# Seven products for eight in the down stage, and finished tiles normalised on ScalarE

## The diff under test

In the down stage two token tiles (128 tokens each) form a pair. The hidden dimension is cut in two halves of 12 chunks and the output in two halves of 512, so a pair is a 2 x 2 x 2 block product. It is formed with seven block products of 12 matmuls each in place of eight. For this, VectorE makes five sums of hidden blocks per pair (`h_sum`), two blocks of wd are changed in place once during the quads (`wd_in_place`), and three sums of wd blocks are made in each half (`wd_sum`), in the room of the gate and up weights. Partial results are copied out of PSUM by ScalarE (`m3_copy`, `down_corner`, `down_z`) and combined by VectorE (`down_pre`, `down_final`). The banks of two pairs alternate.

The normalising of 14 of the 16 finished tiles moves from VectorE to ScalarE: -mean, -mean/std and one pass with scale and bias. The work of tiles 11 to 15 on x1 is placed in other quads, two loads of wd come earlier, and the loads and sums of weights for quads 12 and 13 wait for products of pair 3. The sums of tokens for the second half go to x1n. The diff, cut to its core:

```diff
-HO = tuple(range(0, 11)) + tuple(range(12, 23)) + (11, 23)
+NK = HCN // 2
+DN_BANKS = ((6, 7, 4, 5), (2, 3, 0, 1))
...
     wslot = [at16("t_w0", o_w, 7168), at16("t_w1", o_w + 14336, 7168)]
     slab = at16("t_slab", o_w, 16 * 1024)
-    o_t = o_w + 28672
+    tf = at16("t_tf", o_w, 3 * NK * TG).rearrange("p (s c f) -> p s c f", c=NK, f=TG)
+    o_s = o_w + 28672
+    sg = [at32(f"t_sg{i}", o_s + 2048 * i, TG) for i in range(4)]
+    wo = at16("t_wo", o_s + 4096, NCH * D)
...
+            elif j in (NQ, NQ + 1):
+                e.wait_ge(s_dn, 7 * 3 + (4, 6)[j - NQ])
...
-            if j in (4, 6, 8, 10):
-                rstd_pool(10 + j // 2)
+            if j in (3, 4, 5, 6):
+                rstd_pool(9 + j)
             if j in (2, 3):
                 wd_load(j)
-            elif j in (11, 12):
-                wd_load(j - 11)
+            elif j in (7, 8):
+                wd_load(j - 7)
...
                               start=(opens and kk == 0), stop=(kk == 3), skip_group_check=True)
             mm.then_inc(s_gu, 1)
+
+        def down_product(bank, left, right, opens):
+            for c in range(NK):
+                yield c
+                mm = e.matmul(pb[bank], left[:, c], right[:, c], start=(opens and c == 0), stop=(c == NK - 1),
+                              skip_group_check=True)
+            mm.then_inc(s_dn, 1)
+
+        def down_pair(pair):
+            hh, first, second = pair // 4, pair % 4 == 0, pair % 4 == 1
+            a, b, cc, d = DN_BANKS[pair % 2]
+            done = 4 * NQ * (hh + 1)
+            if first:
+                e.wait_ge(s_silu, done)
+                e.wait_ge(s_wp, 6)
+                e.wait_ge(s_h, done - 4)
+            elif second:
+                e.wait_ge(s_cp, done)
+                e.wait_ge(s_h, done)
+            else:
+                e.wait_ge(s_y2, 4 * (pair - 2) + 1)
+                e.wait_ge(s_pc, 2 * (pair - 2) + 1)
+            for c in down_product(a, h_block(pair, 0, 0), w_block(0, 1), True):
+                if first and c == NK - 1:
+                    e.wait_ge(s_h, done - 1)
+            if not first and not second:
+                e.wait_ge(s_y2, 4 * (pair - 2) + 2)
+                e.wait_ge(s_pc, 2 * (pair - 2) + 2)
+            for c in down_product(b, h_block(pair, 1, 1), w_block(1, 0), True):
+                pass
+            e.wait_ge(s_hp, 5 * pair + 2)
+            e.wait_ge(s_p3, pair + 1)
+            for c in down_product(a, h_block(pair, 0, 1), w_block(1, 1), False):
+                pass
+            e.wait_ge(s_hp, 5 * pair + 5)
+            e.wait_ge(s_dw, pair + 1)
+            e.wait_ge(s_tf, 9 * hh + 3)
+            for c in down_product(cc, h_slot(pair, "s1"), tf[:, 0], False):
+                pass
+            for c in down_product(b, h_block(pair, 1, 0), w_block(0, 0), False):
+                pass
+            e.wait_ge(s_zd, pair + 1)
+            for c in down_product(cc, h_slot(pair, "s7"), tf[:, 1], False):
+                if first and c % 4 == 0:
+                    e.wait_ge(s_tf, 9 * hh + 4 + c // 4)
+            for c in down_product(d, h_slot(pair, "s6"), tf[:, 2], False):
+                if first and c % 4 == 0:
+                    e.wait_ge(s_tf, 9 * hh + 7 + c // 4)
 
         def quad(j):
             hh, q = j // NQ, j % NQ
             if q == 0:
                 e.wait_ge(s_x1D, 128 * (hh + 1))
                 if hh == 1:
...
@@ -467,26 +552,8 @@
         for hh in range(2):
...
+            for pair in range(4 * hh, 4 * hh + 4):
+                down_pair(pair)
...
         def silu(j, i, bank):
             if j > 0:
                 e.wait_ge(s_h, 4 * (j - 1) + i + 1)
+            if j == NQ:
+                e.wait_ge(s_dn, 7 * 4)
             e.activation(out=sg[i], in_=pb[bank], func=AF.Silu, bias=0.0, scale=S_DEQ).then_inc(s_silu, 1)
+
+        def y_norm_act(t):
+            L = NT + t
+            i = L % 2
+            n = 2 * (t - t // 8)
+            e.activation(out=nm[:, i:i + 1], in_=mv[:, 2 * i:2 * i + 1], func=AF.Copy,
+                         bias=0.0, scale=-1.0).then_inc(s_nm, 1)
+            e.wait_ge(s_nm, n + 1)
+            e.wait_ge(s_rs, 2 * L + 2)
+            e.activation(out=nm[:, 2 + i:3 + i], in_=nm[:, i:i + 1], func=AF.Copy,
+                         bias=0.0, scale=rs[:, i:i + 1]).then_inc(s_nm, 1)
+            e.wait_ge(s_nm, n + 2)
+            e.activation(out=ybt(L), in_=ybt(L), func=AF.Identity, bias=nm[:, 2 + i:3 + i],
+                         scale=rs[:, i:i + 1]).then_inc(s_yn, 1)
+
+        def m3_copy(pair):
+            t = 2 * pair
+            e.wait_ge(s_dn, 7 * pair + 1)
+            if pair % 4 == 0:
+                e.wait_ge(s_h, 4 * NQ * (pair // 4 + 1))
+            if t >= NY:
+                e.wait_ge(s_yst[(NT + t) % NY], 16 * (t // NY))
+            e.activation(out=ybt(NT + t)[:, 0:TG], in_=pb[DN_BANKS[pair % 2][0]], func=AF.Copy,
+                         bias=0.0, scale=1.0).then_inc(s_p3, 1)
+
+        def down_corner(pair, i):
+            t = 2 * pair + i
+            e.wait_ge(s_dn, 7 * pair + (3, 5)[i])
+            if i == 0:
+                e.wait_ge(s_dw, pair + 1)
+            elif t >= NY:
+                e.wait_ge(s_yst[(NT + t) % NY], 16 * (t // NY))
+            e.activation(out=ybt(NT + t)[:, TG * i:TG * (i + 1)], in_=pb[DN_BANKS[pair % 2][i]], func=AF.Copy,
+                         bias=0.0, scale=1.0).then_inc(s_pc, 1)
+
+        def down_z(pair):
+            cc, d = DN_BANKS[pair % 2][2:4]
+            e.wait_ge(s_dn, 7 * pair + 4)
+            if pair % 4 == 1:
+                e.wait_ge(s_h, 4 * NQ * (pair // 4 + 1))
+            elif pair % 4 >= 2:
+                e.wait_ge(s_y2, 4 * (pair - 2) + 4)
+            e.activation(out=pb[d], in_=pb[cc], func=AF.Copy, bias=0.0, scale=1.0).then_inc(s_zd, 1)
...
-            for tt in range(8):
-                if NT + 8 * hh + tt != NT + 7:
-                    rstd(NT + 8 * hh + tt)
+            for pair in range(4 * hh, 4 * hh + 4):
+                m3_copy(pair)
+                down_corner(pair, 0)
+                down_z(pair)
+                down_corner(pair, 1)
+                rstd(NT + 2 * pair)
+                y_norm_act(2 * pair)
+                if pair != 3:
+                    rstd(NT + 2 * pair + 1)
+                    if pair != 7:
+                        y_norm_act(2 * pair + 1)
...
         def bn_join(L):
-            e.wait_ge(s_bn, 2 * L + 2)
+            e.wait_ge(s_bn, 2 * L + (3 if L >= NT and L % 2 == 0 else 2))
+            if L >= NT + 2:
+                e.wait_ge(s_yn, L - NT - 1)
             e.bn_aggr(out=mv[:, 2 * (L % 2):2 * (L % 2 + 1)], in_=bst[:, 12 * (L % 2):12 * (L % 2 + 1)]).then_inc(s_ag, 1)
...
+        def wd_in_place(i):
+            c = slice(4 * (i % 3), 4 * (i % 3) + 4)
+            e.wait_ge(s_wd, 64)
+            out, b = ((w_block(0, 1), w_block(1, 1)), (w_block(1, 0), w_block(0, 0)))[i // 3]
+            e.tensor_tensor(out=out[:, c], in0=out[:, c], in1=b[:, c], op=ALU.subtract).then_inc(s_wp, 1)
+
+        def wd_sum(hh, s, i):
+            c = slice(4 * i, 4 * i + 4)
+            if s == 0:
+                e.wait_ge(s_wd, 64)
+                e.wait_ge(s_gu, _gu_done(NQ * (hh + 1) - 2, "N6u"))
+                a, b = w_block(0, 0), w_block(1, 1)
+            else:
+                e.wait_ge(s_gu, _gu_done(NQ * (hh + 1) - 1, "N6u"))
+                e.wait_ge(s_h, 4 * NQ * (hh + 1))
+                e.wait_ge(s_wp, 6)
+                e.wait_ge(s_tf, 9 * hh + i + 1)
+                a, b = (w_block(1, 0), w_block(0, 1))[s - 1], tf[:, 0]
+            e.tensor_tensor(out=tf[:, s, c], in0=a[:, c], in1=b[:, c], op=ALU.add).then_inc(s_tf, 1)
+
+        def h_sum(pair, i):
+            hh = pair // 4
+            n = 5 * pair
+            if pair % 4 == 0:
+                e.wait_ge(s_gu, _gu_done(NQ * (hh + 1) - 1, "N6u"))
+                e.wait_ge(s_h, 4 * NQ * (hh + 1) - 1)
+                if pair > 0:
+                    e.wait_ge(s_dn, 7 * pair)
+            else:
+                e.wait_ge(s_h, 4 * NQ * (hh + 1))
+                e.wait_ge(s_dn, 7 * (pair - 1) + (0, 0, 4, 4, 6)[i])
+            if i in (1, 3):
+                e.wait_ge(s_hp, n + i)
+            blocks = {(r, k): h_block(pair, r, k) for r in range(2) for k in range(2)}
+            out, a, b = ((h_slot(pair, "s7"), blocks[0, 1], blocks[1, 1]), (blocks[0, 1], blocks[0, 1], blocks[0, 0]),
+                         (h_slot(pair, "s6"), blocks[1, 0], blocks[0, 0]), (blocks[1, 0], blocks[1, 0], blocks[1, 1]),
+                         (h_slot(pair, "s1"), blocks[0, 0], blocks[1, 1]))[i]
+            e.tensor_tensor(out=out, in0=a, in1=b, op=ALU.subtract if i in (0, 2) else ALU.add).then_inc(s_hp, 1)
+
+        def down_pre(pair):
+            a, b, cc, d = DN_BANKS[pair % 2]
+            e.wait_ge(s_dn, 7 * pair + 2)
+            e.wait_ge(s_p3, pair + 1)
+            if pair % 4 == 0:
+                e.wait_ge(s_silu, 4 * NQ * (pair // 4 + 1))
```

(215 more changed lines are left out.)

## The computation

```python
x = layernorm(x + attn(x))            # [2, 8192, 1024] f32
#   attn: q, v = x @ Wq.T, x @ Wv.T; 3-level Haar transform along the tokens;
#   coefficients multiplied with weights; inverse transform; @ W_out.T
gate, up = x @ wg.T, x @ wu.T         # hidden 3072, int weights / 127
h = silu(gate) * up
x = layernorm(x + h @ wd.T)           # down: 3072 -> 1024, int weights / 127
```

## The kernel as it stood

| | before |
|---|---|
| time, median of 3 runs | 660.46 us (660.23 to 661.14) |
| profiled execution | 660.55 us |
| its span, slowest core | 659.0 us (cores 655.5 to 659.0) |
| TensorE (PE) busy | 632.0 us, 96% |
| VectorE (DVE) busy | 416.1 us, 63% |
| ScalarE (ACT) busy | 230.6 us, 35% |
| granted TensorE clock | 0.996 to 0.999 of full |

### Its profile

The page is one execution under the profiler, slowest core; times in us unless marked ns, Lnnn a source line. Parts: engine busy times, 40 slices in busy tenths (PEclk is TensorE's granted clock), DMA queues, the critical chain, the costliest instruction groups (busy, mean ns, idle before and its releaser), DMA issues.

```text
span 659.0 us, 9737 instructions; the slowest of 8 cores (655.5 to 659.0 us)
## 1 busy us (share of the span) xinstructions
PE 632.0 (96%) x2949; PEld 290.9 (44%) x3008; DVE 416.1 (63%) x696; ACT 230.6 (35%) x508; POOL 65.8 (10%) x127
## 2 busy tenths in 40 slices
PE   1799999999999999999999999999999999999996
PEld 1445444444444444444444444444444444444442
DVE  1345455677897888888753545587877778433333
ACT  2435423223015555555541000165555554310000
POOL 6910000300001011011110000000001000000000
PEclk9999999999999999999999999999999999999999
DMA  8999996396203532131478101022312211001011
GB/s 196 210 241 211 156 151 85 100 154 130 33 1 120 200 110 83 65 129 65 161 231 152 65 33 64 32 96 73 120 65 99 93 65 65 1 32 65 38 58 64
DMA packets 35235, 67.77 MB, mean 103 GB/s; under 512 B 19184, under 2 KB 19184, under 8 KB 34672
## 3 DMA queue, kind: packets, MB, share of 16 engines
q0 software_dynamic: 13248, 46.14, 28.2%
q1 hardware_dynamic: 21936, 21.01, 12.0%
HBM read 45.12 MB, written 8.39 MB: 81 GB/s over the span
## 4 chain that ended last, share of the span: by engine, by line
PE 92%; DMA 3%; issue 1%; DVE 1%; SPq 1%; ACT 0%; DVEq 0%; ACTq 0%
PE pb L417 42%; PE pb L485 25%; PE pb L342 16%; PE pb L349 8%; DMA t_xr<-xn 3%; PE pb L327 1%; SPq L205 1%; ACT t_sg L584 0%; DVE t_w L693 0%; SPq L210 0%; ACT t_xh L496 0%; DVE pb L721 0%; DVE t_xbf L614 0%; DVE t_bst L664 0%; DVE t_yb L829 0%
## 5 line engine op out<-in xcount | busy, mean ns | idle before, releaser
L417 PE MATMUL pb<-t_x1T,t_w 128*128 128x512 bf16 x753 | 172.8, 379 | 0.8
L485 PE MATMUL pb<-t_wd,t_h 128*128 128x512 bf16 x752 | 165.2, 379 | 0.8
L417 PE MATMUL pb<-t_tx,t_w 128*128 128x512 bf16 x565 | 131.6, 379 | 0.6
L342 PE MATMUL pb<-t_xh,t_slab 128*128 128x512 bf16 x501 | 115.3, 388 | 2.9 <-ACT t_xh L496 2.3
L485 PEld LDWEIGHTS pb<-t_wd,t_h 128*128 128x128 bf16 x768 | 75.2, 98 | 90.6
L417 PEld LDWEIGHTS pb<-t_x1T,t_w 128*128 128x128 bf16 x768 | 75.1, 98 | 90.7 <-issue 0.3
L417 PEld LDWEIGHTS pb<-t_tx,t_w 128*128 128x128 bf16 x576 | 56.2, 98 | 68.4 <-issue 1.3
L342 PEld LDWEIGHTS pb<-t_xh,t_slab 128*128 128x128 bf16 x512 | 50.6, 100 | 64.2 <-issue 7.4
L517 ACT ACTIVATE t_rs<-t_mv,t_cons 128x1 f32<-128x1 f32 x27 | 8.0, 295 | 194.4 <-DVE t_mv L668 194.4
L728 DVE TENSOR_TENSOR pb<-pb,t_yb 128x512 f32<-128x512 f32 x96 | 63.7, 694 | 15.2 <-PE pb L417 14.8
L829 DVE SCALAR_TENSOR_TENSOR t_yb<-pb,t_x1n 128x512 f32<-128x512 f32 x32 | 22.1, 691 | 78.6 <-PE pb L485 78.6
(11 more groups left out here) (51 smaller groups left out, 393.5 us busy)
## 6 DMA issues: line engine op xcount, KB each, us to landing
t_w<-wgu POOLq DMA_DIRECT2D x24, 768.0 KB, 4.1
t_xr<-xn SPq DMA_DIRECT2D x16, 512.0 KB, 13.4
t_xr<-bout POOLq DMA_DIRECT2D x16, 512.0 KB, 57.7
y<-t_yb SPq DMA_DIRECT2D x15, 512.0 KB, 2.6
t_w<-wgu POOLq DMA_DIRECT2D x24, 256.0 KB, 3.1
t_wd<-wd POOLq DMA_DIRECT2D x4, 1536.0 KB, 7.3
t_slab<-wq POOLq DMA_DIRECT2D x8, 256.0 KB, 19.7
t_slab<-wv POOLq DMA_DIRECT2D x8, 256.0 KB, 21.3
```

The source lines that it names most:

```text
L342: mm = e.matmul(pb[2 * (b % 2) + si], slabt(c, si)[:, 128 * kk:128 * (kk + 1)], xh[:, u // 2, kk, TG * (u % 2):TG * (u % 2 + 1)], start=(k ...
L417: mm = e.matmul(pb[bank], w[:, 128 * kk:128 * (kk + 1)], x[:, kk, :], start=(opens and kk == 0), stop=(kk == 3), skip_group_check=True)
L485: mm = e.matmul(pb[_down_bank(t, n)], h[:, hc * 1024 + 128 * tt:hc * 1024 + 128 * (tt + 1)], wd[:, D * hc + TG * n:D * hc + TG * (n + 1)], ...
```

## Measured

Change in run time: +2.6%.

The changed kernel takes 677.67 us (median of 4 runs, 677.27 to 678.54); the kernel before took 660.42 us beside it. The ratio is 1.026 (95% interval 1.024 to 1.028): it is slower by 17.3 us. The prediction of slower held, but the time lies above its range of 662 to 677 us.

What follows compares the result with a forecast made beforehand. TensorE, busy for 96% of the span, was taken to bound the kernel. Terms 6.4 + 19 + 3 + 2 + 0.8 - 20.6 made +10.6 us, so 670.5 us, range 662 to 677, with chance 0.84 of slower.

Steps and rivals of the forecast that it cites:

- Matmuls out: Down stage on TensorE: leaving out 96 of 768 matmuls, 0.215 us each, gives 20.6 us back.
- Waits ahead of the third product in the later pairs: Down stage: the copy stands behind the previous pair's normalising on ScalarE, 1.6 us, four times, 6.4 us.
- Second pair of each half and first third product: VectorE's extra sums in each half's first pair: 9 us of waiting plus 0.5 in the pair itself, twice, 19 us.
- Return to gate and up: After the down stage, gate and up wait for two weight sums behind the pair's join: about 3 us.
- Gate and up quads: VectorE gets statistics and norm in the same quads, 12.4 us of work in 12.1: about 2 us.
- The tail: End of the kernel: one subtract more, 0.8 us.

## Afterwards

### Why the prediction had the direction and missed the size

The main cause: 96 matmuls less give 20.7 us, but in the down stages TensorE waits 22.7 us for a ScalarE copy that its third product of each pair needs, and 3.0 us more at the return to gate and up, and the matmuls behind the three longest waits took 5.6 us too long. The copy's data is ready early; it stands in ScalarE's program behind the normalising of the two tiles before, which waits for VectorE. With that copy moved ahead of the normalising and nothing else changed, the kernel took 655.3 us, against 677.7 us with the change as made and 659.6 to 660.4 us before. With six of the nine weight sums of each half left out and the copy where it was, it took 664.3 us, still above the kernel before.

- **Matmuls out, 20.6 us.** Right. A product of 12 takes 2.59 us in the trace after.
- **Waits ahead of the third product in the later pairs, forecast 1.6 us each, 6.4 together.** Right in mechanism and nearly in size: 1.76 us, four times, 7.0 us. With the normalising back on VectorE these waits vanished and the kernel took 666.6 us. What made it right was to count the chain from the join (which merges a tile's statistics) through 1/std to the copy against the 5.2 us of two products.
- **Second pair of each half and first third product, forecast 19 us.** Right in mechanism, too large: 0.57, 7.18, 0.70 and 7.22 us, 15.7 in all. VectorE's sums did set it: with six of nine weight sums left out the wait of 7.18 us fell to 2.03 us and the kernel took 664.3 us. The 28 us of work on VectorE was a good count, 27.9 us from the pair's first matmul at 346.15 to the end of the last join at 374.02. The table load, counted whole at 1.28 us, ran at 370.67 while VectorE still worked on the second tile, so little of it reached TensorE; in the kernel without the six sums the wait with a load in it was only 0.27 us longer than those without one. The first pair itself also ran 1.0 us longer than the 18.1 us counted (346.15 to 365.25). And the parts that the forecast names, 28 + 1.28 - 23.3, make 6.0 us and not its 9; it does not say where the other 3 come from. The chain from the last join's end to the third product, which it does not list here, took 3.75 us (374.02 to 377.77).
- **Return to gate and up, forecast 3 us.** Right: 2.99 us, released by a weight sum.
- **Gate and up quads, forecast 2 us.** Too small: the first twelve quads took 148.7 us for 145.3, +3.4. VectorE makes statistics and norm in the same quad, and two wd blocks are changed in place later on; that these are the cause is read from the traces, and no run took them out.
- **The tail, forecast 0.8 us.** 7.3 us after the last matmul in place of 6.5.
- **The step that failed: the sum took every matmul at full speed and had no term for the clock.** After the waits TensorE's granted clock was 0.50 in places (1.2 GHz of 2.4). The product behind the 7.18 us wait took 4.69 us, the one behind 7.22 us took 4.35 us, and the 16 matmuls behind the 2.99 us wait took 5.14 us in place of 3.45: 2.1 + 1.8 + 1.7 = 5.6 us that no wait shows. With the copy moved early the product that had stood behind the 7.18 us wait ran in 2.59 us again. This is the largest single part of the miss: the forecast was +10.6 us, the spans differ by 18.0, and of these 7.4 us the clock has 5.6.

The Trainium skill, "TensorE: Matmul & The Clock Gate", section "Part 1: The HAM clock gate (the "warmup" mystery)", says that the slow state is the default and that activity releases it; the 0.50 granted behind the 7.18 us wait and the 0.98 in the stretch that followed it agree. By that rule a long wait should have been priced with a slow product behind it.

The terms as measured: 7.0 + 15.7 + 3.0 + 3.4 + 0.8 + 5.6 - 20.7 = +14.8 us. Of the 18.0 us between the spans, 1.2 more lie ahead of the first quad, and about 2 us in gaps of 0.1 to 0.2 us between products, such as a period of 20.05 us from third product to third product (400.07 to 420.12) where 18.13 + 1.76 make 19.89. The miss would have been larger without luck: the 3.3 us too many for the first and second pairs stand against 0.6 us too few for the later pairs and 1.4 us too few for the quads.

Two estimates inside the term of the later pairs were low. From the start of y to 1/std the forecast counted 1.6 + 0.8 us and left out the join's own 0.2 us, and the 1024-wide pass on ScalarE took 1.24 us where 1.0 was taken from the 512-wide copies; the third product started 7.1 us after the pair's end (392.97 to 400.07) where 6.8 was forecast. The Trainium skill, "ScalarE: Activation LUTs", section "What ACT_TABLE_LOAD costs", gives a cost for an ACTIVATE with a per-partition bias that makes 1.13 us for 1024 elements, an estimate, and adds 0.09 us for each per-partition operand; this pass has a per-partition scale too, which makes about 1.23 us, an estimate again, and the trace's 1.24 us agrees.

### What to carry to other kernels

When work moves to an engine that has slack, look at what stands behind it in that engine's program: an operation that TensorE needs soon must not stand behind one that waits for a third engine. Here one copy placed earlier was worth 22 us, more than the matmuls that the scheme saves. And price a wait of TensorE of a few microseconds with the slow matmuls that follow, not with its own length alone.

### What was not expected of the hardware

Waits of the same length do not always bring the clock down. In the changed kernel the 2.99 us wait at the return to gate and up is there on all 8 cores, and on all 8 the 16 matmuls behind it took 5.0 to 5.1 us. With the copy moved early the same 2.99 us wait is there on all 8 cores, and on cores 0, 1 and 7 the 16 matmuls ran at full clock (3.61 us in the timeline, against 5.30). In that kernel's second half a wait of 2.31 us shows it too, on core 1 and on core 2 (TensorE's timeline):

```profile
600.11 4.44 PE L458 MATMUL pb<-t_tf,t_hs 128*128 128x512 bf16 x12 [2.31 <-DVE pb L880]
```

```profile
596.75 2.75 PE L458 MATMUL pb<-t_tf,t_hs 128*128 128x512 bf16 x12 [2.31 <-DVE pb L880]
```

Four of the eight cores had slow matmuls behind it, up to 1.7 us longer, and four had none, while no wait of 1.76 us was followed by any on the slowest core of the changed kernel. With the copy early and six weight sums left out as well, the 2.99 us wait was followed by full clock on five cores and cost the most on core 7, which is that kernel's slowest:

```profile
420.27 6.57 PE L451 MATMUL pb<-t_x1T,t_w 128*128 128x512 bf16 x16 [2.99 <-DVE t_w L824]
426.68 3.62 PE L451 MATMUL pb<-t_x1n,t_w 128*128 128x512 bf16 x16
```

There the 16 matmuls took 6.41 us in place of 3.45, at a granted clock of 0.53 over that stretch. The clock was therefore a term of 0 to 3.0 us behind each wait of 2.3 to 3.0 us, and differed between cores that did the same work. Behind the waits of 6.8 to 7.2 us of the changed kernel it was there on all 8 cores, 1.3 to 3.0 us each. What decides between these values on a core, no run here shows.
